# A six-sublayer decoder block on eight cores: loads in a new order, biases as diagonals, and several reorderings of keys and values

## The chip, the cores and the metric

The kernel runs on the eight cores of one Trainium2 chip. Each core computes one sequence of the batch by the same program and shares nothing with the others, so the cores differ only in their data and in how their clocks and transfers happen to fall. A core has five engines that run their own instruction streams and wait for one another on semaphores: TensorE (PE in the rows; PEld is its weight load), VectorE (DVE), ScalarE (ACT), GpSimd (POOL) and SyncE (SP, which here only starts transfers). The metric is the device time of the slowest core, in microseconds, as a median over runs.

## The reference

Every core takes x (128 tokens of width 128, float32) and a context of 120 tokens, and adds six sublayers to x in turn, each on a plain layer norm of x (the last two attention-like ones with details as below):

```
x = x + linear_attention(norm(x))            # elu(q)+1, elu(k)+1, 16 heads of 8; biases bq, bk, bv, bo
x = x + cross_attention_0(ctx, norm(x), mask)  # 16 heads of 64; keys of ctx and of x itself; out layer norm
x = x + experts(norm(x))                     # router (bias br), sigmoid, top 8 of 32, gate*up, plus a shared expert
x = x + retention(norm(x))                   # rotated q, k; silu on q, k, v; decay mask; group norm
x = x + cross_attention_1(ctx, norm(x))      # 8 heads of 64; the keys of ctx are rotated
x = x + ternary_ffn(norm(x))                 # weights made -1, 0, 1 by a threshold; gelu; two rms norms
```

In linear attention KV = sum over tokens of elu1(k) v, and the output is (q KV) / (q sum(k) + 1e-6), projected by Wo. Nothing else of it matters here.

## The kernel before, in words

The program is written out by hand for each engine: no scheduler moves anything, and the order of the instructions in the source is the order on the engine. All activations are one tile of 128 by 128, and the sublayers follow one another strictly, since each needs the sum before it. Within a sublayer PE makes projections from hT (the normalised x, transposed), VectorE and ScalarE carry PSUM banks to SBUF, and PE goes on.

**Loads.** SP starts x, ctx, a one-row bias tensor, the mask twice, the tail of the `lin` weights, then the values, queries and output weights of the first cross attention (`xat0`), and after them everything else in the order of use. ScalarE's queue starts `con` (identity and vectors), the q, k, v weights of `lin`, the block mask, and the keys' weights of `xat0`. All pieces of a tensor are column ranges of one wide DRAM tensor.

**The head** (linear attention up to the first cross attention's hT). VectorE takes the statistics of x (L809 to L814), GpSimd raises the variance to the power -0.5, VectorE writes xn (L850), PE transposes it (L365), VectorE copies hT (L856), and PE projects (L387, L353). The biases bk and bv enter as a matmul of a row of ones with the bias row (L388, L349). `k_n`, `q_n`, `k_f`, `q_f` are the elu steps on VectorE, with the exponentials on ScalarE; `kv_b` holds KV and the sums of k; `den` is the denominator; `o_T` the quotient; the matmul `psum<-lin_sb,o_T` is the projection by Wo. The context is normalised beside it (`cst`, `cag`, `crstd`, `cn`) and turned (L394) into `c0T`, from which PE makes the context's keys and values. `hT` of the first cross attention is written at L964.

**Filler.** Matmuls of a tile of ones, `psum<-warm_b` by `keep_warm(columns, bank)`, are put where PE would else stand still; their results are never read.

```
            keep_warm(5 * BANK, 6)
            pe.wait_ge(s["ln_var"], FEED + 1)
            keep_warm(7 * BANK, 6)
            turn_h(FEED, 0)
```

**Attention** (`cross(a, ...)`, a = 0 and 1) works in units of four heads. `guard(u)` makes rounded scores from `aq_r` and `ak_r`, VectorE takes their maxima, `scores(u)` makes the exact ones from `aq` and `ak`, `take_off(u)` subtracts the maxima, ScalarE exponentiates into `p_c` (context) and `p_l` (own tokens), `weigh(u)` multiplies by the values, `sums(u)` makes the denominators, ScalarE turns them into `inverse` by a logarithm and an exponential, VectorE multiplies (`o_t`), and `project(u)` applies the output weights. Between the two attentions GpSimd rotates the second attention's context keys: two products into `kx` and a sum into `ak` (L1436, L1440).

**Experts, retention, last layer.** The experts run from the router's matmul (`psum<-moe_sb,hT`) to the last matmul of `experts_out` (L685). In retention VectorE rotates q and k, ScalarE applies SiLU to the kept and rotated halves and to the values (`r_v`, in two halves), and PE makes the scores in two groups (L709, L721).

## Time and profile before

| | before |
|---|---|
| median of 3 runs | 105.99 us (105.98 to 106.02) |
| the profiled execution | 105.07 us |
| span of its slowest core (core 5) | 103.5 us |
| spans of the eight cores | 98.8 to 103.5 us |
| PE busy, of the slowest core's span | 94.5 us (91%) |
| VectorE, ScalarE, GpSimd busy | 55.5, 54.0, 17.8 us |

The span runs from the first to the last instruction of a core; the profiled execution's time is 1.57 us longer than its slowest span. PE's busy share contains its filler. The profile also tells the clock that TensorE was granted, as a share of its full 2.4 GHz: 1.00 or 0.50 in any stretch that does not cross a change.

### The profile page before, as it was taken

How to read it: one execution, taken by the hardware profiler on the slowest of the kernel's cores; microseconds unless marked ns; L12 is line 12 of the kernel's file. 1: busy time of each engine (PE TensorE's matmuls, PEld its weight loads, DVE VectorE, ACT ScalarE, POOL GpSimd, SP SyncE). 2: the span in 40 equal slices, each digit the busy share in tenths (PEclk: the TensorE clock that was granted, in tenths of full speed). 3: DMA queues.
4: the chain of work that ended last, by engine and by line, in shares of the span. 5: the costliest groups of instructions: out<-in, count | busy, mean ns of one | idle time of the engine just before them, and what ended most of it. 6: DMA issues, size and time to landing. Idle time of an engine off the chain costs nothing.

```text
span 103.5 us, 2301 instructions; the slowest of 8 cores (98.8 to 103.5 us)
## 1 busy us (share of the span) xinstructions
PE 94.5 (91%) x732; PEld 70.2 (68%) x732; DVE 55.5 (54%) x170; ACT 54.0 (52%) x122; POOL 17.8 (17%) x26
## 2 busy tenths in 40 slices
PE   4959999999999999978999998999999889988990
PEld 1326697797678687838999973958843766763670
DVE  4356213169777596555488993692474385034241
ACT  0504136974695477836477807089121644585480
POOL 5222002640153600192000001003100100400000
PEclk9999557999999999996699999999999999999997
DMA  1799999999999710000000000000000000000000
GB/s 34 131 266 216 253 385 362 303 311 305 312 353 338 252 40 0 0 6 0 0 3 0 0 0 6 0 0 0 6 0 0 0 3 0 3 0 9 0 0 25
DMA packets 2601, 10.15 MB, mean 98 GB/s; under 512 B 292, under 2 KB 1181, under 8 KB 1949
## 3 DMA queue, kind: packets, MB, share of 16 engines
q1 hardware_dynamic: 2013, 9.13, 27.9%
q10 hardware_dynamic: 576, 0.87, 4.1%
q8 instruction: 6, 0.10, 0.4%
q14 instruction: 6, 0.05, 0.2%
HBM read 9.94 MB, written 0.07 MB: 97 GB/s over the span
## 4 chain that ended last, share of the span: by engine, by line
PE 68%; DVE 10%; issue 6%; ACT 6%; DMA 5%; SPq 1%; DVEq 1%; ACTq 0%
PE psum L335 37%; DMA bias_sb<-bias 5%; PE psum L564 4%; PE psum L520 3%; PE psum L506 3%; PE psum L509 2%; PE psum L489 2%; PE psum L741 2%; PE psum L353 2%; PE psum L573 2%; PE psum L659 2%; PE psum L359 2%; DVE o_t L804 2%; PE psum L541 2%; DVE t_lt L897 1%
## 5 line engine op out<-in xcount | busy, mean ns | idle before, releaser
L335 PE MATMUL psum<-warm_b 128*128 128x512 bf16 (+2 forms) x65 | 18.6, 417 | 2.1 <-DVE warm_b L829 1.5
L335 PEld LDWEIGHTS psum<-warm_b 128*128 128x128 bf16 x65 | 6.6, 106 | 8.4 <-issue 4.6
L1156 ACT ACT_TABLE_LOAD x8 | 10.3, 1283 | 3.1 <-DVE v L843 3.0
L335 PE MATMUL psum<-hT,moe_sb 128*128 128x128 f32 x66 | 9.6, 312 | 0.0
L335 PEld LDWEIGHTS psum<-hT,moe_sb 128*128 128x128 f32 x66 | 9.2, 226 | 0.0
L1427 POOL TENSOR_TENSOR p_s<-p_c,p_l 128x512 f32<-128x512 f32 x4 | 5.1, 1276 | 16.7 <-ACT p_l L1257 13.1
L921 DVE TENSOR_REDUCE nmax<-psum 128x4 f32<-128x992 f32 x6 | 7.1, 1188 | 1.2 <-PE psum L489 1.2
L804 DVE TENSOR_TENSOR o_t<-psum,inverse 128x128 f32<-128x128 f32 x12 | 2.9, 286 | 8.1 <-ACT inverse L1269 8.1
L335 PEld LDWEIGHTS psum<-hT,xat_sb 128*128 128x128 f32 x48 | 5.6, 191 | 1.4 <-issue 1.3
L335 PE MATMUL psum<-hT,xat_sb 128*128 128x128 f32 x48 | 6.1, 280 | 0.2 <-DVE hT L1120 0.2
L1318 ACT ACTIVATE arena<-psum,con_sb 128x128 f32<-128x128 f32 x16 | 4.6, 369 | 2.7 <-PE psum L335 2.7
L804 DVE TENSOR_TENSOR arena<-psum,rows_sb 128x512 f32<-128x512 f32 (+1 forms) x7 | 4.0, 610 | 3.5 <-PE psum L721 2.1
L995 DVE SCALAR_TENSOR_TENSOR arena<-psum,con_sb,arena 128x128 f32<-128x128 f32 x16 | 4.7, 344 | 2.2 <-PE psum L335 1.5
L1400 POOL TENSOR_TENSOR wv_lo<-xat_sb,wv_hi 128x512 fp32r<-128x512 f32 x3 | 3.8, 1271 | 9.6 <-ACT wv_hi L1204 9.6
L564 PE MATMUL psum<-p_c,v_c 120*64 120x128 f32 x48 | 5.0, 281 | 0.3 <-DVE o_t L804 0.2
L506 PE MATMUL psum<-aq,ak 64*120 64x128 f32 x48 | 5.2, 289 | 0.0
L564 PE MATMUL psum<-p_l,v_l 128*64 128x128 f32 x48 | 4.8, 272 | 0.0
L506 PEld LDWEIGHTS psum<-aq,ak 64*120 64x120 f32 x48 | 3.6, 179 | 1.9 <-issue 1.9
L509 PE MATMUL psum<-aq,ak 64*128 64x128 f32 x48 | 4.7, 272 | 0.0
L1254 ACT ACTIVATE p_c<-psum,mcol 120x512 f32<-120x512 f32 x4 | 2.7, 683 | 3.5 <-PE psum L520 3.5
L804 DVE TENSOR_TENSOR diag<-con_sb,nmax 128x512 fp32r<-128x512 f32 x6 | 4.2, 693 | 0.6
L520 PE MATMUL psum<-diag,ones_r 128*128 128x512 f32 x12 | 4.4, 446 | 0.1
(239 smaller groups left out, 193.4 us busy)
## 6 DMA issues: line engine op xcount, KB each, us to landing
xat_sb<-xat SPq DMA_DIRECT2D x3, 512.0 KB, 10.2
ret_sb<-ret SPq DMA_DIRECT2D x1, 1536.0 KB, 24.5
xat_sb<-xat SPq DMA_DIRECT2D x1, 1280.0 KB, 12.3
moe_sb<-moe SPq DMA_DIRECT2D x1, 1104.0 KB, 15.2
down_sb<-down SPq DMA_DIRECT2D x1, 1088.0 KB, 21.2
moe_sb<-moe SPq DMA_DIRECT2D x1, 1024.0 KB, 17.6
rows_sb<-rows SPq DMA_DIRECT2D x1, 568.0 KB, 10.5
xat_sb<-xat ACTq DMA_DIRECT2D x1, 512.0 KB, 7.9
```

The lines of the kernel that those rows point to most:

```text
L335: return mm(out, w, m, start=True, stop=True)
L506: mm(bank(b + h, rows=slice(0, S2))[:, i * S:(i + 1) * S], ak[half, p, 0:S2], aq[half, p, :], start=(i == 0), stop=False, skip_group_check ...
L509: mm(bank(b + h)[:, (2 + i) * S:(3 + i) * S], ak[half, p, S2:KEYS], aq[half, p, :], start=False, stop=False, skip_group_check=True)
L520: last = mm(split(bank(b + h), 2), ones_r[:], wide(m[:, 2 * h * S:2 * (h + 1) * S], 2), start=False, stop=True, skip_group_check=True)
L564: last = mm(weighed_in(a, u, i)[half, :], v[a][:, 4 * u + 2 * i + h, :], p[u % 2][0:rows_, at:at + S], start=((i == 0 or u == units - 1) a ...
L804: return V.tensor_tensor(out, a, b, ALU.mult)
L921: V.tensor_reduce(out, src, AX_X, ALU.max, negate=True).then_inc(s["at_max"], 1)
L995: V.scalar_tensor_tensor(out=out, in0=up, scalar=b, in1=g, op0=ALU.add, op1=ALU.mult)\
L1156: A(warm[:, at:at + 1], ones_f[0:1, 0:1], func)
L1318: A(si[:, j, i * S:(i + 1) * S], bank(1 + j % 2)[:, i * S:(i + 1) * S], ACT.Silu, bias=vec("bg", 4 * j + i)).then_inc(s["mo_silu"], 1)
L1400: P.tensor_tensor(wv_lo[:, at], part(tile, table, "v", i * BANK, BANK), wv_hi[:, at].bitcast(F32), ALU.subtract).then_inc(s["wv_lo"], 1)
L1427: P.tensor_tensor(p_s[:], p_c[u % 2][:], p_l[u % 2][:], ALU.add).then_inc(s["at_added"], 1)
```

## The change

It consists of independent parts. (1) Every piece that is loaded alone becomes a DRAM tensor of its own; `xat0`'s keys move from ScalarE's queue to SP's, ahead of its values and queries; the mask (both rows in one transfer) and the tail of `lin` move to ScalarE's queue; the bias row is gone. (2) The biases bk, bv, bo, br come as vectors within `con`; VectorE multiplies the identity by each (`diagonal`), and PE adds ones times that diagonal, ahead of the projection. (3) VectorE's and PE's order in the head is new: hT before the context's statistics, a shorter elu for k, the exponents of k and the values first on ScalarE, and less filler. (4) The `inverse` tile has two buffers. (5) GpSimd's rotation of the second attention's keys waits for the router weights (`mo_w`). (6) In retention ScalarE's SiLU of rotated k stands ahead of that of the values, and PE's order follows. (7) In the second attention keys are projected ahead of queries, VectorE copies the second group's rounded keys, VectorE instead of GpSimd makes the sum `p_s`, and the last unit's denominators come from one sum `p_t`. (8) Less filler ahead of three norms.

```
             load(x[:], x_d, "x_in")
             load(cx[:], ctx_d, "ctx_in")
-            load(bias[:], bias_d, "bias_in")
-            for at in (0, HD):
-                load(mrow8[at:at + 1, :], mask_d, "mask_in")
-            piece(lin, lin_d, LIN, "wo", "experts", "block_in")
-            piece(xat0, xat0_d, XAT0, "v", "v", "v0_in")
...
+            piece(xat0, "xat0_k", "k0_in")
+            piece(xat0, "xat0_v", "v0_in")
+            piece(xat0, "xat0_q", "q0_in")
...
-            keep_warm(BANK + 2 * S, 6)
+            lay_bias(bank(2, D), b_k, 1)
+            keep_warm(2 * S, 6)
             turn_h(LINEAR, 0)
+            lay_bias(bank(7, D), b_v, 2)
+            keep_warm(S, 6)
...
-            keep_warm(4 * BANK, 6)
+            keep_warm(3 * BANK + 2 * S, 6)
             turn_h(RETENTION, 0)
...
-            pe.wait_ge(s["re_vs"], 1)
-            pe.wait_ge(s["re_krot"], 2)
-            kept_scores((4, 5))
             pe.wait_ge(s["re_qrs"], 1)
             pe.wait_ge(s["re_krs"], 1)
             rotated_scores(0)
+            pe.wait_ge(s["re_vs"], 1)
+            kept_scores((4, 5))
...
-            keep_warm(4 * BANK, 5)
+            keep_warm(3 * BANK + 2 * S, 5)
             turn_h(XATT1, 1)
...
-            keep_warm(7 * BANK, 6)
+            keep_warm(5 * BANK, 6)
             turn_h(FEED, 0)
...
+            def diagonal(out, column):
...
+                V.tensor_scalar(out[:], ident[:, 0:out.shape[1]], column, None, ALU.mult).then_inc(s["diagonal"], 1)
...
-                queries_keys(0)
-                if a == 1:
-                    queries_keys(1, "q")
-                    guard(0)
-                    queries_keys(1, "k")
-                else:
+                if a == 0:
+                    queries_keys(0)
                     queries_keys(1)
                     guard(0)
+                else:
+                    queries_keys(0, ("k", "q"))
+                    queries_keys(1, "k")
+                    guard(0)
+                    queries_keys(1, "q")
...
-                    if n:
-                        act.wait_ge(s["at_normed"], pair_no(a, 2 * u))
+                    if n >= 2:
+                        act.wait_ge(s["at_normed"], 2 * (n - 1))
...
-                    for k, done in ((ak_r, "at_k_r"), (ak, "at_k_out")):
-                        A(k[:, n:2 * n, S2:KEYS], split(bank(5, n * S), n), ACT.Copy).then_inc(s[done], 1)
+                    A(ak[:, n:2 * n, S2:KEYS], split(bank(5, n * S), n), ACT.Copy).then_inc(s["at_k_out"], 1)
...
             rotated(0, "q")
+            rotated(1, "k")
             retained(0, 7)
-            rotated(1, "k")
             retained(1, 1)
...
+            pool.wait_ge(s["mo_w"], 1)
             for i, name in ((0, "cosX"), (1, "sinX")):
```

The first place is PE in the head, from the first bias on. Before (`bias_sb` is the bias row, `cn` the normalised context):

```order
L387 MATMUL psum<-lin_sb,hT 128x128 [waits lin_in,bias_in,h_ok]
L388 MATMUL psum<-bias_sb,ones_f 128x128
L353 MATMUL psum<-hT,lin_sb 128x128
L387 MATMUL psum<-lin_sb,hT 128x128
L388 MATMUL psum<-bias_sb,ones_f 128x128
L394 MATMUL psum<-con_sb,cn 128x120 [waits cx_norm]
L345 MATMUL psum<-x_sb,con_sb 128x128
L349 MATMUL psum<-bias_sb,ones_f 128x128
L335 MATMUL psum<-warm_b 128x512
L335 MATMUL psum<-warm_b 128x128
L335 MATMUL psum<-v,k_f 128x129 [waits la_vf,la_kf]
L335 MATMUL psum<-warm_b 128x512
```

And of the change (`b_k`, `b_v` are the diagonals):

```order
L353 MATMUL psum<-b_k,ones_f 128x128 [waits diagonal]
L337 MATMUL psum<-warm_b 128x256
L369 MATMUL psum<-con_sb,xn 128x128 [waits ln_norm]
L353 MATMUL psum<-b_v,ones_f 128x128 [waits diagonal]
L337 MATMUL psum<-warm_b 128x128
L357 MATMUL psum<-lin_sb,hT 128x128 [waits lin_in,h_ok]
L357 MATMUL psum<-lin_sb,hT 128x128
L357 MATMUL psum<-hT,lin_sb 128x128
L337 MATMUL psum<-warm_b 128x512
L337 MATMUL psum<-v,k_f 128x129 [waits la_vf,la_kf]
L347 MATMUL psum<-x_sb,con_sb 128x128
L402 MATMUL psum<-con_sb,cn 128x120 [waits cx_norm]
```

The bias matmuls now stand ahead of the projections, the wait for `bias_in` is gone, and between the projections and KV only 512 filler columns are left; the turn of the context and the residual stand behind KV.

The second place is VectorE over the same stretch. Before:

```order
L850 TENSOR_SCALAR xn<-x_sb,ag,rstd 128x128 [waits ln_rstd]
L852 BN_STATS cst<-cx 120x6 [waits ctx_in]
L853 BN_AGGR cag<-cst 120x2 [waits v_link]
L854 TENSOR_SCALAR crstd<-cag 120x1 [waits v_link]
L856 COPY hT<-psum 128x128 [waits ln_turned]
L860 TENSOR_SCALAR gk<-con_sb 128x1 [waits con_in]
L860 TENSOR_SCALAR gk<-con_sb 128x1
L861 TENSOR_SCALAR gk<-con_sb 128x1
L863 TENSOR_SCALAR cn<-cx,cag,crstd 120x128 [waits cx_rstd]
L866 TENSOR_SCALAR k_n<-psum 128x128 [waits la_k]
L868 TENSOR_SCALAR q_n<-psum,con_sb 128x128 [waits la_q]
L871 TENSOR_SCALAR k_n<-k_n 128x128 [waits la_kexp]
```

And of the change:

```order
L844 TENSOR_SCALAR b_k<-con_sb 128x128 [waits con_in]
L844 TENSOR_SCALAR b_v<-con_sb 128x128
L852 TENSOR_SCALAR xn<-x_sb,ag,rstd 128x128 [waits ln_rstd]
L853 TENSOR_SCALAR gk<-con_sb 128x1
L855 COPY hT<-psum 128x128 [waits ln_turned]
L857 BN_STATS cst<-cx 120x6 [waits ctx_in]
L860 TENSOR_SCALAR k_n<-psum 128x128 [waits la_k]
L862 BN_AGGR cag<-cst 120x2 [waits v_link]
L864 TENSOR_SCALAR q_n<-psum,con_sb 128x128 [waits la_q]
L866 SCALAR_TENSOR_TENSOR k_f<-psum,k_n 128x128 [waits la_kexp]
L869 TENSOR_SCALAR cn<-cx,cag,crstd 120x128 [waits cx_rstd]
L871 TENSOR_SCALAR q_n<-q_n 128x128 [waits la_qexp]
```

Two diagonals stand ahead of xn, the context's statistics behind hT, and `k_f` follows its exponential directly, while `cn` moved behind `k_f`.

The third place is GpSimd between the two attentions. Before (`kx` are the rotated halves of the second attention's context keys):

```order
L1388 TENSOR_TENSOR resb<-res,rows_sb 128x128 [waits rows_in,res_ok]
L1436 TENSOR_TENSOR kx<-kx,rows_sb 128x480 [waits cx_k1_out] x2
L1440 TENSOR_TENSOR ak<-kx 128x4x120 [waits cx_k1_cos,cx_k1_sin]
L1388 TENSOR_TENSOR resb<-res,rows_sb 128x128 [waits ln_norm]
L1400 TENSOR_TENSOR wv_lo<-xat_sb,wv_hi 128x512 [waits wv_hi]
```

And of the change:

```order
L1396 TENSOR_TENSOR resb<-res,rows_sb 128x128 [waits rows_in,res_ok]
L1445 TENSOR_TENSOR kx<-kx,rows_sb 128x480 [waits mo_w,cx_k1_out]
L1445 TENSOR_TENSOR kx<-kx,rows_sb 128x480 [waits cx_k1_out]
L1449 TENSOR_TENSOR ak<-kx 128x4x120 [waits cx_k1_cos,cx_k1_sin]
L1396 TENSOR_TENSOR resb<-res,rows_sb 128x128 [waits ln_norm]
```

The order is the same; the first product now waits for the experts' router weights.

## Rows read from the trace of the kernel before

**Rows 1.** All cores: span, mean granted TensorE clock

```profile
core 4: 98.8 us, clock 1.000
core 5: 103.5 us, clock 0.944
```

**Rows 2.** PE by stretches, core 5: us, PE busy (matmuls), clock, DMA share, GB/s

```profile
6.50:9.95 3.45, 2.72 (x15) 1.00 1.00 231
9.95:16.78 6.83, 6.83 (x29) 0.50 1.00 325
...
44.10:47.50 3.40, 2.20 (x12) 1.00 0.02 5
47.50:50.91 3.41, 3.41 (x18) 0.50 0.00 0
```

**Rows 3.** Timeline of the head, core 5: start, length, engine, line, operation

```profile
5.29 0.45 PE L365 MATMUL psum<-con_sb,xn 128*128 128x128 f32 x1
...
6.51 0.29 DVE L856 COPY hT<-psum 128x128 f32<-128x128 f32 x1
...
7.23 0.46 PE L387 MATMUL psum<-lin_sb,hT 128*128 128x128 f32 x2 [1.07 <-DMA bias_sb<-bias]
...
18.21 0.41 DVE L964 TENSOR_SCALAR hT<-psum,gk,con_sb 128x128 f32<-128x128 f32 x1 [0.72 <-PE psum L365]
```

**Rows 4.** Timeline of the head, core 4

```profile
6.36 0.46 PE L387 MATMUL psum<-lin_sb,hT 128*128 128x128 f32 x2 [0.75 <-DMA lin_sb<-lin]
6.50 0.42 DVE L863 TENSOR_SCALAR cn<-cx,cag,crstd 120x128 f32<-120x128 f32 x1 [0.38 <-POOL crstd L1410]
...
7.34 0.29 DVE L866 TENSOR_SCALAR k_n<-psum 128x128 f32<-128x128 f32 x1 [0.41 <-PE psum L388]
...
8.14 0.23 DVE L871 TENSOR_SCALAR k_n<-k_n 128x128 f32<-128x128 f32 x1
...
8.47 0.29 DVE L873 SCALAR_TENSOR_TENSOR k_f<-psum,k_n 128x128 f32<-128x128 f32 x1
...
9.39 0.44 PE L335 MATMUL psum<-v,k_f 128*128 128x129 f32 x2
...
10.38 0.46 PE L353 MATMUL psum<-q_f,kv_b 128*128 128x128 f32 x2 [0.22 <-DVE kv_b L880]
...
12.35 0.39 PE L353 MATMUL psum<-lin_sb,o_T 128*128 128x128 f32 x2
...
15.16 0.41 DVE L964 TENSOR_SCALAR hT<-psum,gk,con_sb 128x128 f32<-128x128 f32 x1 [0.57 <-PE psum L365]
```

**Rows 5.** DMA issues, core 5: KB, us from issue to landing

```profile
lin_sb<-lin ACTq DMA_DIRECT2D x1, 192.0 KB, 4.5
```

**Rows 6.** Timeline of the experts, core 4: router and last output matmuls

```profile
43.97 0.38 PE L353 MATMUL psum<-moe_sb,hT 128*128 128x32 f32 x2 [0.55 <-DVE hT L983]
...
55.79 1.10 PE L685 MATMUL psum<-down_sb,arena 128*128 128x128 f32 x8
```

**Rows 7.** The same on core 5

```profile
47.01 0.38 PE L353 MATMUL psum<-moe_sb,hT 128*128 128x32 f32 x2 [0.54 <-DVE hT L983]
...
60.46 1.10 PE L685 MATMUL psum<-down_sb,arena 128*128 128x128 f32 x8
```

**Rows 8.** Timeline ahead of the experts, core 5

```profile
43.59 2.35 POOL L1436 TENSOR_TENSOR kx<-kx,rows_sb 128x480 f32<-128x480 f32 x2 [7.49 <-ACT kx L1300]
...
44.90 1.12 DVE L825 TENSOR_SCALAR xn<-res,ag,rstd 128x128 f32<-128x128 f32 x1 [0.70 <-ACT rstd L1163]
```

**Rows 9.** Timeline of retention and of the second attention, core 5

```profile
70.39 0.58 ACT L1348 ACTIVATE r_v<-psum 128x512 f32<-128x512 f32 x1
...
84.45 0.50 PE L489 MATMUL psum<-ak_r,aq_r 64*128 64x256 f32 x4 [0.47 <-ACT ak L1278]
```

**Rows 10.** Timeline ahead of the last layer, core 5

```profile
95.81 0.35 DVE L825 TENSOR_SCALAR xn<-res,ag,rstd 128x128 f32<-128x128 f32 x1
...
96.53 0.27 PE L365 MATMUL psum<-con_sb,xn 128*128 128x128 f32 x1
```

More of the change, by code:

```diff
@@ L193, in build_program @@
         nmax = sb("nmax", [128, 2, 4])
-        ln_sum, inverse = sb("ln_sum", [128, 2 * S]), sb("inverse", [128, 2 * S])
+        ln_sum, inverse = sb("ln_sum", [128, 2 * S]), [sb(f"inverse{i}", [128, 2 * S]) for i in range(2)]
         diag = [sb(f"diag{i}", [S, 4, S], F32R) for i in range(2)]
@@ L345, in lay, with lay_bias @@
                 return mm(out, ident, what, start=start, stop=False, skip_group_check=True)
-            def lay_bias(out, name, start=True):
-                return mm(out, ones_f[0:1, :], part(bias, BIAS, name), start=start, stop=False, skip_group_check=True)
+            def lay_bias(out, what, n, start=True):
+                pe.wait_ge(s["diagonal"], n)
+                return mm(out, ones_f[:], what[:], start=start, stop=False, skip_group_check=True)
             def add_to(out, w, m):
@@ L415, in _, with context_keys @@
             one(bank(3, 1, slice(0, S2)), mrow[0:1, :], ones_b[0:1, 0:1]).then_inc(s["mask_col"], 1)
-            def context_keys(g):
-                for i in range(4):
+            lay_bias(bank(0, D), b_o, 3, start=False)
+            def context_keys(g, some=range(4)):
+                for i in some:
                     last = one(bank(5 + g)[:, i * S2:(i + 1) * S2], part(xat0, XAT0, "k", (4 * g + i) * 128, 128), c0T[:])
-                last.then_inc(s["cx_k0"], 1)
+                    if i == 3:
+                        last.then_inc(s["cx_k0"], 1)
             def context_values(i, b):
@@ L859, in _ @@
-            for a in range(2):
-                V.tensor_scalar(gk[:, a:a + 1], vec(f"g_l{a}"), (1 + EPS) ** -0.5, None, ALU.mult)
-            V.tensor_scalar(gk[:, 2:3], vec("bq"), 1.0, None, ALU.add)
+            dve.wait_ge(s["ctx_in"], 16)
+            V.bn_stats(cst[:, 0:6], cx[:]).then_inc(s["v_link"], 1)
+            links[0] += 1
+            dve.wait_ge(s["la_k"], 1)
+            V.tensor_scalar(k_n[:], bank(2, D), 0.0, None, ALU.min).then_inc(s["la_kneg"], 1)
+            dve.wait_ge(s["v_link"], links[0])
@@ L866, in _ @@
-            V.tensor_scalar(k_n[:], bank(2, D), 0.0, None, ALU.min).then_inc(s["la_kneg"], 1)
-            dve.wait_ge(s["la_q"], 1)
-            V.tensor_scalar(q_n[:], bank(1, S), vec("bq"), 0.0, ALU.add, ALU.min).then_inc(s["la_qneg"], 1)
-            for n, done in ((k_n, "la_kexp"), (q_n, "la_qexp")):
-                dve.wait_ge(s[done], 1)
-                link(V.tensor_scalar(n[:], n[:], -1.0, 1.0, ALU.add, ALU.add))
-                if n is k_n:
-                    V.scalar_tensor_tensor(out=k_f[:], in0=bank(2, D), scalar=1.0, in1=k_n[:], op0=ALU.add, op1=ALU.max)\
-                        .then_inc(s["la_kf"], 1)
@@ L875, in _ @@
-            V.scalar_tensor_tensor(out=q_f[:], in0=bank(1, S), scalar=gk[:, 2:3], in1=q_n[:], op0=ALU.add, op1=ALU.max)\
-                .then_inc(s["la_qf"], 1)
+            dve.wait_ge(s["la_qexp"], 1)
+            link(V.tensor_scalar(q_n[:], q_n[:], -1.0, 1.0, ALU.add, ALU.add))
             block = part(lin, LIN, "block")
@@ L884, in _ @@
             mul(o_T[:], bank(2, S), den[:]).then_inc(s["la_o"], 1)
+            diagonal(b_r, vec("br"))
+            for a in range(2):
+                V.tensor_scalar(gk[:, a:a + 1], vec(f"g_l{a}"), (1 + EPS) ** -0.5, None, ALU.mult)
             def ternary(i, name, steps):
@@ L1444, in _ @@
             low_h(2)
-            added(1)
     return nc
@@ L1525, in _layout @@
     out["ffn"] = pack(FFN, NFFN, up=a["L1_ffn_w_up"].T, down=pairs(a["L1_ffn_w_down"].T))
+    for name, (whole, table, first, last) in PIECES.items():
+        out[name] = np.ascontiguousarray(out[whole][:, table[first][0]:sum(table[last])])
+    for whole in ("lin", "xat0", "moe"):
+        del out[whole]
     return out
```

157 lines of the change are left out of this document (82 added, 75 removed).

## Prediction

> **What bounds the kernel now.** I read the cores first, then PE's stretches, then the timelines of the places that the change touches. The slowest core, 5, has a span of 103.5 us, core 4 one of 98.8 [rows 1], though all run the same program. The stretches of PE say where the 4.7 us lie: core 5 has two in which the granted clock is 0.50, the lower of the two levels (1.2 GHz instead of 2.4), 6.83 us from 9.95 and 3.41 us from 47.50 [rows 2]; core 4's mean clock is 1.000, so it has none. Ahead of each fall PE was busy for 2.72 of 3.45 us and 2.20 of 3.40 us; within the low stretches it is busy throughout.
>
> What they cost is read by setting the same pieces of work beside each other on both cores. From the first projection (L387) to the first cross attention's hT (L964) core 4 takes 15.16 - 6.36 = 8.80 us and core 5 18.21 - 7.23 = 10.98 [rows 3, 4]: the first low stretch costs 2.18. From the router's matmul to the last output matmul of the experts core 4 takes 55.79 - 43.97 = 11.82 and core 5 60.46 - 47.01 = 13.45 [rows 6, 7]: the second costs 1.63. The rest of the 4.7 us is a first projection that starts 0.87 us later on core 5, and small change. Elsewhere the sublayers follow one another strictly, so an edit pays only where it shortens what the next hT waits for, or where it changes the clock. PE's busy share tells nothing, since filler counts in it.
>
> The sum is made against the profiled execution: 105.07 us, which is the span of 103.5 and 1.57 around it. The median of the runs is 105.99, 0.92 above it; I take the difference over to the median. About 0.2% (0.2 us) is what a measurement of this kernel can tell from no change.
>
> **a. Where the head starts: -0.63.** On core 5 the first projection starts at 7.23, and what it waited for last is the bias row's DMA [rows 3]. The row is gone. Next late are the weights and hT. On core 4 the weights ended the wait, at 6.36 [rows 4]; on core 5 the 192 KB of q, k, v weights take 4.5 us from their issue [rows 5], so they too should be there by 6.1 to 6.4. hT: the transposition starts at 5.29 and takes 0.45, but the copy starts at 6.51 only [rows 3], since the context's statistics are ahead of it on VectorE; with hT first it may start near 5.85 and end near 6.15, and PE starts near 6.3. I take 6.6, between this and 7.23, since the first cross attention's key weights now sit early in SP's queue and share the DMA engines with these weights, whose share is already 1.00 there [rows 2]. Bounds: 0 (weights not before 7.23) and -0.9 (6.3).
>
> The diagonals are two more VectorE passes ahead of xn. Passes of 128 by 128 take 0.23 to 0.29 us [rows 4], in the time in which VectorE otherwise waits for GpSimd's power; that wait covers them, and without it they cost some 0.5. The nearest row for such a pass beside GpSimd is cn at 0.42 on core 4 [rows 4]; if the diagonals take as long and end after the power, I put the loss at up to 0.2, within the bounds.
>
> **b. The head's chain: -0.9.** Full-clock lengths are read on core 4 [rows 4]. From L387 at 6.36 to the KV matmul at 9.39 are 3.03 us. `k_n` waits at 7.34 for the bias matmul (L388) behind its projection; with the bias laid ahead, it comes about 0.4 earlier. The extra pass over `k_n` (8.14, then 8.47 for the next: 0.33) is gone. `k_f` ends at 8.76, and KV starts at 9.39, behind filler and queue of PE: with 512 filler columns and nothing else ahead, some 0.5 of these 0.63 go. Together -1.2. Given back: `cn` and the q steps move behind `k_f` on VectorE, so q_f and the quotient's parts come later than today's 10.38 - 9.39 = 0.99 after KV; with two more passes of 0.23 to 0.29 it is about 1.5 (+0.5). The Wo matmul (12.35) now has three key matmuls ahead of it instead of four (-0.2). Net -0.9. Bounds: -0.3 (cn and q end the chain anyway) and -1.3 (nothing given back).
>
> **c. xn ahead of the experts: -0.77.** On core 5 this xn takes 1.12 us from 44.90, so it ends at 46.02; GpSimd's two products into `kx` run from 43.59 to 45.94 [rows 8], and end just before. The xn of the same shape ahead of the last layer takes 0.35 [rows 10]. With GpSimd's products waiting for the router weights (`mo_w`) they no longer stand beside it: 0.35 - 1.12 = -0.77, on the path, since PE waits for hT behind it. The Trainium skill ("SBUF — State Buffer", section on who interferes with whom) says that a VectorE tensor_scalar or copy in its two-port modes and GpSimd share a pair of ports, which whoever is first holds for its whole instruction; the trace agrees, 1.12 against 0.35, and the rule speaks against any product moved beside such an instruction. What the moved work costs: behind `mo_w` VectorE's instructions in the experts are mostly sums and products with one operand in PSUM, and that they are not held is what I assume; if they are, the bound is the whole of GpSimd's work, rival 4. I take nothing. The new wait has only GpSimd's own sum into `ak` and `resb` behind it, which are needed at the second attention, whose guard stands at 84.45 [rows 9].
>
> **d. The second low stretch goes: -1.63.** The fall at 47.50 on core 5 follows a stretch with PE busy 2.20 of 3.40 us [rows 2], and the hole in it is PE waiting for this xn, in which it stands idle; core 4 does not fall. With 0.77 of the idle time gone I expect the fall to fail to come. Bounds: -1.63 [rows 6, 7] and 0.
>
> **e. The first low stretch stays: 0.** In the head there is less filler, but also less time; PE's share before the fall was 2.72 of 3.45 us [rows 2], and nothing in the change fills it. Bounds: -2.18 if it goes; a loss if the stretch lengthens, rival 5.
>
> **f. Retention: +0.15.** The values' SiLU takes 0.58 [rows 9], and the rotated k now stands ahead of it: the rotated scores come earlier, the values later. They are needed for the product after the scores, so some of that may appear: 0 to +0.5; I take 0.15.
>
> **g. The second attention: -0.05.** The guard's matmul (L489) at 84.45 waits for ScalarE's `ak` copy [rows 9]. Keys first, and VectorE making the rounded copy, take one copy off ScalarE, but the queries come later. The sum `p_s` goes from GpSimd to VectorE, and the extra sum `p_t` comes (one pass, about 0.3 by [rows 4]) against two matmuls that it saves. A second `inverse` saves a wait for its buffer. Bounds -0.3 and +0.3.
>
> **h. Filler: -0.23.** Ahead of the last layer xn is done at 95.81 + 0.35 = 96.16, the transposition on PE (L365) starts at 96.53 [rows 10]; 0.37 later, with filler ahead of it that is now 1024 columns shorter. Part of the 0.37 is the signal's own way; between 0 and -0.37 I take -0.23. The trims ahead of the two other norms are smaller, and I take them at 0.
>
> Sum: -0.63 - 0.9 - 0.77 - 1.63 + 0.15 - 0.05 - 0.23 = -4.06: the profiled execution near 101.0, the median 105.99 - 4.06 = 101.9.
>
> **The rivals.**
> 1. The second low stretch stays (d is 0): 101.9 + 1.63 = 103.5. For it: xn is shorter, but PE still stands idle for it, and the trims of filler take activity away elsewhere. Against it: core 4 does without.
> 2. Neither low stretch: 101.9 - 2.18 = 99.7. For it: core 4 shows that the head can run without a fall. Against it: the change gives less filler in the head.
> 3. The head gives nothing, because the q, k, v weights land late beside the keys' weights, or because den and q now end the chain: a and b fall out, 101.9 + 1.53 = 103.4. For it: the DMA share is at 1.00 there [rows 2]. Against it: core 4 had its weights at 6.36 [rows 4].
> 4. GpSimd's rotation holds VectorE in the experts, as it held xn: its two products run 2.35 us [rows 8], 1.18 each, and the sum behind them has the size of one, so up to 3.53, and 101.9 + 3.5 = 105.4. For it: the row of xn. Against it: another kind of instruction on VectorE.
> 5. The slower one: the clock. Less filler makes PE less busy ahead of the first fall and behind it, so the low clock comes and stays on into the matmuls of the first cross attention, which are dense. The full-clock terms (a, b, c, f, g, h) are worth -2.43. Its two stretches on core 5 cost 3.81 us today, over 10.24 us, that is 0.37 per us, since part of the work does not wait for PE; where all of it does, an us at half the clock costs 0.5. The change is lost from a cost of 3.81 + 2.43 = 6.24, that is from 12.5 us of low clock at 0.5. With 13.66 us (twice 6.83), all of it on dense matmuls, it is 105.99 - 2.43 + 6.83 - 3.81 = 106.6. For it: the head loses most of its filler, and core 5's fall comes there already. Against it: the head also has less time to stand idle in. In a sentence by itself: the Trainium skill ("TensorE: Matmul & The Clock Gate", Part 1) says that the throttled clock is the default and activity is what releases it, which speaks against every trim here; the trace shows the two levels, 1.00 and 0.50 [rows 2].
>
> **How the numbers follow.** My forecast 0.48 (its own range 101.2 to 103.0, from the bounds of a, b, f, g); rival 1 0.17; rival 2 0.14; rival 3 0.08; rival 4 0.04; rival 5 0.09. The range of 99.6 to 104.2 takes in the forecast and rivals 1 and 3 and most of rival 2 and leaves out rivals 4 and 5 and about 0.05 of rival 2. Rivals 1 to 4 are all faster than before by over 0.2%; the ends of rival 4 (its bound is the whole product) give 0.01 to no change. So faster 0.90, same 0.01, slower 0.09.
>
> **What the changed profile would show.** (a) The first projection starts near 6.6 and its wait no longer ends with the bias. (b) KV starts about 1.8 us after it at full clock (3.03 on core 4 before). (c) xn ahead of the experts takes 0.35, and GpSimd's products stand inside the experts, with VectorE's durations beside them unchanged. (d) No 0.50 clock after 40 us on the slowest core; one 0.50 stretch of about the same length in the head (e). (g, h) the guard's wait ends with VectorE or ScalarE as long after hT as before; the last transposition less than 0.37 behind xn. The prediction is wrong if a core shows more low clock than before, if the weights end the first wait after 7, or if VectorE's instructions in the experts end with GpSimd's.

## The result

The changed kernel takes 103.55 us in the median (103.20 to 103.98), against 105.98 before in the same session: a ratio of 0.976 (95% interval 0.974 to 0.978), or -2.4 us. The forecast was 101.9, with 99.6 to 104.2. The direction and this range hold, but the forecast's own range of 101.2 to 103.0 does not: the wide one holds because it took in rivals 1 and 3, at 103.5 and 103.4. The gain is 0.6 of what was forecast, and it does not come from where most of the work of the change lies.

The profiled execution took 103.20, with a slowest span of 101.1 on cores 1 and 6. Medians and ranges below are over all executions of a run; the ratios, each against the kernel before in the same session, leave out executions in which one die ran longer and at a lower clock than the other, or which took over 1.5% more than the kernel's fastest, and where only one is left no ratio is given.

The cores of the changed kernel (span, mean granted clock):

```profile
core 1: 101.1 us, clock 1.000
core 3: 98.9 us, clock 0.993
core 6: 101.1 us, clock 1.000
```

Here the two slowest cores have a clock of 1.000, which in [rows 1] was that of the fastest. To see where the time went, compare the moments at which VectorE finishes each sublayer's hT (start plus length). Core 5 of the kernel before; its first cross attention's hT is in [rows 3]:

```profile
46.58 0.29 DVE L983 COPY hT<-psum 128x128 f32<-128x128 f32 x1 [0.55 <-PE psum L365]
63.87 0.29 DVE L1054 COPY hT<-psum 128x128 f32<-128x128 f32 x1 [0.55 <-PE psum L365]
79.77 0.41 DVE L1120 TENSOR_SCALAR hT<-psum,gk,con_sb 128x128 f32<-128x128 f32 x1 [0.56 <-PE psum L365]
96.91 0.29 DVE L1137 COPY hT<-psum 128x128 f32<-128x128 f32 x1 [0.75 <-PE psum L365]
```

Core 1 of the changed kernel:

```profile
18.28 0.41 DVE L969 TENSOR_SCALAR hT<-psum,gk,con_sb 128x128 f32<-128x128 f32 x1 [1.26 <-PE psum L369]
45.92 0.29 DVE L988 COPY hT<-psum 128x128 f32<-128x128 f32 x1 [0.55 <-PE psum L369]
61.58 0.29 DVE L1059 COPY hT<-psum 128x128 f32<-128x128 f32 x1 [0.55 <-PE psum L369]
77.80 0.41 DVE L1125 TENSOR_SCALAR hT<-psum,gk,con_sb 128x128 f32<-128x128 f32 x1 [0.56 <-PE psum L369]
94.50 0.29 DVE L1142 COPY hT<-psum 128x128 f32<-128x128 f32 x1 [0.55 <-PE psum L369]
```

| stretch on the slowest core | before | after | measured | forecast |
|---|---|---|---|---|
| start to hT of the first cross attention (a, b, e) | 18.62 | 18.69 | +0.07 | -1.53 |
| to hT of the experts (c) | 28.25 | 27.52 | -0.73 | -0.77 |
| to hT of retention (d) | 17.29 | 15.66 | -1.63 | -1.63 |
| to hT of the second attention (f) | 16.02 | 16.34 | +0.32 | +0.15 |
| to hT of the last layer (g, h) | 17.02 | 16.58 | -0.44 | -0.28 |

The sum is -2.41, the whole difference. c and d, both from one added wait on GpSimd, are the gain; the head, in which parts 1 to 3 of the change were made, gives nothing on the slowest core. Two groups of rows say why. Core 3, at full clock (TensorE's and VectorE's timeline, then the loads with KB and us to landing):

```profile
6.68 0.68 PE L357 MATMUL psum<-lin_sb,hT 128*128 128x128 f32 x4 [0.20 <-DVE hT L855]
8.48 0.46 PE L337 MATMUL psum<-v,k_f 128*128 128x129 f32 x2 [0.68 <-DVE k_f L866]
10.02 0.46 PE L357 MATMUL psum<-q_f,kv_b 128*128 128x128 f32 x2 [0.75 <-DVE q_f L876]
11.36 0.29 DVE L797 TENSOR_TENSOR o_T<-psum,den 128x128 f32<-128x128 f32 x1 [1.18 <-ACT den L1199]
13.16 0.46 PE L357 MATMUL psum<-lin_sb,o_T 128*128 128x128 f32 x2 [1.24 <-DMA lin_sb<-lin_out]
```

```profile
lin_sb<-lin_out ACTq DMA_DIRECT2D x1, 80.0 KB, 9.5
lin_sb<-lin_groups ACTq DMA_DIRECT2D x1, 64.0 KB, 7.1
```

The chain up to KV is as fast as forecast (1.80 us). But o_T is done at 11.65 and Wo starts at 13.16, behind `lin_out`, the tail of `lin`, which was moved to the end of ScalarE's queue. On four of the eight cores `kv_b` waits as well, 0.25 to 1.20 us, for `lin_groups`, the block mask ahead of it on that queue. Core 7:

```profile
9.64 0.29 DVE L875 TENSOR_SCALAR kv_b<-lin_sb,psum 128x128 f32<-128x128 f32 x1 [1.20 <-DMA lin_sb<-lin_groups]
```

Core 1 shows the second reason (timeline, then PE by stretches with its busy time and clock):

```profile
7.24 1.19 PE L357 MATMUL psum<-lin_sb,hT 128*128 128x128 f32 x4
9.66 0.77 PE L337 MATMUL psum<-v,k_f 128*128 128x129 f32 x2 [0.38 <-DVE k_f L866]
11.35 0.77 PE L357 MATMUL psum<-q_f,kv_b 128*128 128x128 f32 x2 [0.29 <-DVE q_f L876]
14.51 0.65 PE L357 MATMUL psum<-lin_sb,o_T 128*128 128x128 f32 x2
```

```profile
9.60:13.20 3.60, 3.25 (x12) 2.68 (x13) 1.57 (x7) 1.47 (x6) 0.65 (x2) 1.00 1.01 328
```

The same matmuls take 0.77 instead of 0.46, and 1.19 instead of 0.68: this core runs at the lower of the two levels, although the stretch says clock 1.00. Every core starts there, in the kernel before too: the first six filler matmuls of 512 columns take 2.72 us on each, 0.45 apiece, where ten of them take 2.50, 0.25 apiece, at full clock later (core 3, at 89.31). The clock in the rows shows the later falls, from 1.00 to 0.50, and not this start, so a mean clock of 1.000 does not say that a core had no low stretch. Where the low start lasts beyond KV I call it a late start. Cores 1, 4 and 6 are still in it when Wo starts (14.51, 14.33, 14.18), and come so late that they never wait for `lin_out`; core 5 leaves it by 10.9 and then waits 0.51 for `lin_out`. The Trainium skill ("TensorE: Matmul & The Clock Gate", "Seeing it yourself") says that the recorded clock events have been seen to be unreliable; this case agrees, and the durations of equal matmuls are the test.

### The profile page after: what moved, and what is told of

It is laid out like the page before. It is cut to its first block, busy times and chain, and to the rows that moved or that the text cites. A ratio compares the mean times of both kernels' runs of the same rounds, so it can differ in the third digit from the quotient of the medians.

```text
span 101.1 us, 2286 instructions; the slowest of 8 cores (98.9 to 101.1 us)
## 1 busy us (share of the span) xinstructions
PE 91.8 (91%) x722; PEld 69.1 (68%) x722; DVE 56.6 (56%) x177; ACT 53.5 (53%) x121; POOL 16.7 (16%) x25
## 4 chain that ended last, share of the span: by engine, by line
PE 63%; DVE 13%; issue 7%; ACT 7%; DMA 5%; ACTq 1%; DVEq 1%
PE psum L337 33%; DMA lin_sb<-lin_qkv 5%; PE psum L557 4%; PE psum L519 3%; PE psum L357 3%; PE psum L505 3%; DVE arena L797 3%; PE psum L566 2%; PE psum L508 2%; PE psum L488 2%; PE psum L734 2%; PE psum L653 2%; PE psum L363 2%; PE psum L715 1%; PE psum L369 1%
## 5 line engine op out<-in xcount | busy, mean ns | idle before, releaser
L337 PE MATMUL psum<-warm_b 128*128 128x512 bf16 (+2 forms) x59 | 16.3, 404 | 1.7 <-DVE warm_b L822 1.5
L337 PEld LDWEIGHTS psum<-warm_b 128*128 128x128 bf16 x59 | 5.9, 105 | 7.5 <-issue 4.3
L337 PE MATMUL psum<-hT,moe_sb 128*128 128x128 f32 x66 | 8.0, 277 | 0.0
L337 PEld LDWEIGHTS psum<-hT,moe_sb 128*128 128x128 f32 x66 | 7.6, 192 | 0.0
L1435 POOL TENSOR_TENSOR p_s<-p_c,p_l 128x512 f32<-128x512 f32 x3 | 3.8, 1277 | 10.4 <-ACT p_l L1266 8.0
L1445 POOL TENSOR_TENSOR kx<-kx,rows_sb 128x480 f32<-128x480 f32 x2 | 2.4, 1205 | 14.8 <-DVE w L1037 14.8
```

The source lines that it names most:

```text
L337: return mm(out, w, m, start=True, stop=True)
L1435: P.tensor_tensor(p_s[:], p_c[u % 2][:], p_l[u % 2][:], ALU.add).then_inc(s["at_added"], 1)
```

## The experiments

**Filler back in the head.**

```
-            keep_warm(2 * S, 6)
+            keep_warm(BANK + 2 * S, 6)
             turn_h(LINEAR, 0)
             lay_bias(bank(7, D), b_v, 2)
-            keep_warm(S, 6)
+            keep_warm(BANK, 6)
```

> The changed kernel with the head's filler of before put back: 768 columns instead of 256 ahead of the turn of hT, 512 instead of 128 behind it. Theory (the trimmed filler left TensorE at the lower clock, where it is from the first matmul on, and the records do not show that start): on every core the first projection's four matmuls take about 0.68 us together and not 1.19, as they did on cores 0, 2, 3 and 7 of the changed kernel and on all cores of the kernel before. hT of the first cross attention comes at 16.4 to 17.4 us on all cores instead of up to 18.8, and the median falls by 1.0 to 1.5 us to 102.0 to 102.5. A later low stretch of 3.41 or 6.83 us may still come. Rival (the filler is not what decides, the start differs by chance from run to run): three or four cores still project at 1.19 us, the time stays at 103.5 within 0.4. Second rival (the filler is on the path): the first projection starts later than 7.24 us and the time rises by 0.2 to 0.5.

103.78 us, ratio 0.981 (0.973 to 0.989): no gain. All eight cores are now at full clock by the end of the first projection. But they then stand and wait, and three of them fall to the lower clock for 6.83 us, one for 3.41. Core 6 (timeline, then stretches):

```profile
14.34 0.77 PE L357 MATMUL psum<-lin_sb,o_T 128*128 128x128 f32 x2 [1.77 <-DMA lin_sb<-lin_out]
```

```profile
10.30:13.75 3.45, 1.90 (x13) 1.61 (x13) 1.06 (x7) 0.99 (x4) 0.21 (x1) 1.00 0.99 315
13.75:20.57 6.82, 6.23 (x17) 4.09 (x18) 1.35 (x5) 3.58 (x7) 2.10 (x3) 0.50 1.01 341
```

PE stands idle for 1.77 us ahead of Wo, from 12.57 on, and 1.18 of them lie in the stretch ahead of the fall, in which PE is busy for only 1.90 of 3.45 us. So the theory of the slow start was right about the clock and wrong about the time: with the load late, a start in time gains nothing.

**Both small loads early.** `lin_groups` and `lin_out` go to SP's queue, ahead of the keys.

```
             load(cx[:], ctx_d, "ctx_in")
+            piece(lin, "lin_groups", "groups_in")
+            piece(lin, "lin_out", "block_in")
             piece(xat0, "xat0_k", "k0_in")
...
-            piece("lin_groups", "groups_in")
-            piece("lin_out", "block_in")
```

> The changed kernel with two small loads, the block mask (lin_groups) and the tail of lin (lin_out), moved from ScalarE's queue to SP's ahead of the first cross attention's keys. Theory: on cores at full clock the Wo matmul waits for lin_out (13.16 on core 3, with o_T done at 11.65, and 13.30 on core 5 with o_T done at 12.52), because its rows of 640 bytes stand behind SP's 512 KB pieces. Early, Wo follows the third key matmul: hT of the first cross attention comes 0.5 to 1.2 us earlier on such cores. On the cores at the lower clock (1, 4, 6) o_T is done at 13.3 and lin_out there already, so they gain nothing, and they are the slowest: the median changes by less than 0.4 us. Rival (the 144 KB ahead of the keys delay k0, v0, q0 and the DMA engines are the bound): the first key matmuls or the first context values wait, and the time rises by up to 0.5.

100.76 us, ratio 0.948 (0.940 to 0.956), which is 2.8 us below the changed kernel: far more than expected, and the sentence that the slowest cores gain nothing was wrong. That sentence was read from one execution, whose slowest cores started late. In the changed kernel's three other executions the slowest cores, at 101.4 to 101.9 us, have mean clocks of 0.941 to 0.966, so there it was falls that set the time. With the loads early, KV to Wo (start to start) is 3.35 to 3.37 us on seven cores of the profiled execution; the eighth has a fall, and none a late start. In the slowest of the other executions (103.00) a single core came at 101.0, with clock 0.992.

**Only the added wait, on the kernel before.**

```
+            pool.wait_ge(s["mo_w"], 1)
             for i, name in ((0, "cosX"), (1, "sinX")):
```

> The kernel before with one addition: GpSimd's rotation of the second attention's keys waits for the router weights (part 5 of the change alone). Theory (this part carries the whole gain of the change, and the head gives nothing): xn ahead of the experts takes 0.35 instead of 1.12, hT of the first cross attention to hT of the experts takes 27.5 instead of 28.25 us on all cores, and no core has a second low stretch in 44 to 51 us, which cost 1.63 us: 105.98 - 0.73 - 1.63 = 103.6. Rival (the second low stretch went because of the other parts): 105.98 - 0.73 = 105.25, with cores at 0.50 clock near 44 to 51 us. A second rival (products beside the experts hold VectorE): router to the last output matmul takes more than 11.82 at full clock.

103.67 us, ratio 0.981 (0.976 to 0.986): this one line gives what all eight parts give together. hT to hT of the experts is 27.5 on all cores, that of retention 15.66 to 15.67, and no core falls between 20 and 95 us. Core 4:

```profile
44.55 0.34 DVE L825 TENSOR_SCALAR xn<-res,ag,rstd 128x128 f32<-128x128 f32 x1 [0.70 <-ACT rstd L1163]
45.89 0.38 PE L353 MATMUL psum<-moe_sb,hT 128*128 128x32 f32 x2 [0.54 <-DVE hT L983]
50.53 2.37 POOL L1437 TENSOR_TENSOR kx<-kx,rows_sb 128x480 f32<-128x480 f32 x2 [14.77 <-DVE w L1032]
57.72 1.10 PE L685 MATMUL psum<-down_sb,arena 128*128 128x128 f32 x8
```

From the router to the last matmul are 11.83 us, as on core 4 in [rows 6] (11.82): the moved products hold nobody there.

**Retention in its old order.**

```
-            rotated(1, "k")
             retained(0, 7)
+            rotated(1, "k")
             retained(1, 1)
```

(and on PE the scores of heads 4 and 5 ahead of the rotated ones again).

> The changed kernel with retention in the order of before: ScalarE's SiLU of the first values ahead of that of rotated k, and the scores of heads 4 and 5 ahead of the first rotated scores. Theory (ScalarE stood idle for 0.5 us ahead of rotated k, and the first values' SiLU of 0.58 filled that hole): hT of retention to hT of the second attention takes 16.02 instead of 16.34 us, the time falls by 0.3 to 103.2. Rival (the 0.32 comes from the wait on values in PE's order alone, or is given back later): no change within 0.2.

103.41 us (101.47 to 113.27), ratio 0.965 (0.954 to 0.977) from two executions. The head differs from execution to execution by more than the effect, so the stage decides: hT to hT is 16.02 to 16.04 on all eight cores, 0.3 less. ScalarE on core 1, first of the changed kernel, then of this one:

```profile
66.42 0.62 ACT L1351 ACTIVATE arena<-arena 128x512 f32<-128x512 f32 x1
67.56 0.63 ACT L1351 ACTIVATE arena<-arena 128x512 f32<-128x512 f32 x1 [0.53 <-DVE arena L794]
68.10 1.07 ACT L1356 ACTIVATE r_v<-psum 128x512 f32<-128x512 f32 x2
```

```profile
62.92 0.62 ACT L1352 ACTIVATE arena<-arena 128x512 f32<-128x512 f32 x1
63.44 0.59 ACT L1357 ACTIVATE r_v<-psum 128x512 f32<-128x512 f32 x1
64.07 0.63 ACT L1352 ACTIVATE arena<-arena 128x512 f32<-128x512 f32 x1
64.60 0.58 ACT L1357 ACTIVATE r_v<-psum 128x512 f32<-128x512 f32 x1
```

Rotated k comes from VectorE; ScalarE stands idle 0.53 us for it in the new order, and both values stand behind it: from the first row shown to the end of the second value are 2.75 us, against 2.26 in the old order. ScalarE's order and PE's were put back together, so what share each has in the 0.3 is not shown.

**Early loads and old retention.**

> The two small loads early (lin_groups and lin_out on SP's queue ahead of the keys) and retention in the order of before, together, on the changed kernel. Theory (the two act on different stages and add up): hT of the first cross attention near 14.6 to 15.2 us on most cores, hT of retention to hT of the second attention 16.02 instead of 16.34, and the median 0.3 below that of the early loads alone (100.76), near 100.4. Rival (0.32 less in a later stage shifts where the clock falls and costs it again): the same time as the early loads alone within 0.2.

100.12 us, ratio 0.943 (0.933 to 0.952). The stage takes 16.02 to 16.04 again; the median is 0.6 below the early loads alone, from a different session, so the 0.3 is shown by the stage and only not contradicted by the time.

**The same with the head's filler.**

> As the run with early loads and retention's old order, and with the head's filler of before put back (768 columns ahead of hT's turn, 512 behind it). Theory (filler makes the start at the lower clock end in time on every core, and with the loads early there is no hole behind KV any more for the clock to fall in): no core projects at 1.19 us, no low stretch behind 8 us, all spans within 1 us of each other, and the slowest core is what the fastest is otherwise: 99.8 to 100.2. Rival (the filler delays the first projection by 0.3 us, and a late start of the full clock has become rare anyway): 0 to 0.4 above the same kernel without it.

99.48 us (99.37 to 100.48), ratio 0.943 (0.936 to 0.951), the same ratio as without the filler. The median is 0.6 below that run's in the same session, but its executions (99.09 to 102.83) overlap with these, so a gain in the usual execution is not shown. What differs is the worst one: without the filler one of six took 102.83, with two cores at 100.7 and 100.8; with it no core of any execution spans more than 98.5, and none of the profiled one projects at 1.19. Against the theory, two cores still fall near 11.0 for 3.41 us in the execution of 100.48.

**Early loads without the added wait.**

```
-            pool.wait_ge(s["mo_w"], 1)
```

> The changed kernel with the two small loads early, and without GpSimd's wait for the router weights, so that the rotation of the second attention's keys stands beside xn of the experts again. Theory: xn ahead of the experts takes 1.1 instead of 0.35, hT of the first cross attention to hT of the experts 28.25 instead of 27.5, and some cores have the low stretch near 42 to 48 us of 3.41 us that costs 1.6: 100.76 + 0.75 + 1.63 = 103.1. Rival (the low stretch depends on more than this hole): 100.76 + 0.75 = 101.5.

101.78 us, ratio 0.961 (0.952 to 0.971), 1.0 above the early loads. xn is long again, and two of eight cores fall behind it. Core 2 (timeline; stretches):

```profile
40.03 2.36 POOL L1444 TENSOR_TENSOR kx<-kx,rows_sb 128x480 f32<-128x480 f32 x2 [7.47 <-ACT kx L1308]
41.34 1.13 DVE L820 TENSOR_SCALAR xn<-res,ag,rstd 128x128 f32<-128x128 f32 x1 [0.70 <-ACT rstd L1170]
```

```profile
40.50:43.90 3.40, 1.92 (x12) 1.18 (x11) 1.56 (x3) 0.97 (x4) 3.09 (x3) 1.00 0.00 0
43.92:47.33 3.41, 3.41 (x18) 3.41 (x18) 1.31 (x8) 2.79 (x7) 0.00 (x0) 0.50 0.00 0
```

The stage to the experts' hT is 28.28 to 28.32 us on all cores, the next one 17.29 on the two that fall. The time is nearer to the rival's 101.5 than to the theory's 103.1: a long xn does not always bring a fall, and the cores that fall are not always the slowest.

**Only `lin_out` early.** As the run with both loads early, with `lin_groups` left on ScalarE's queue.

> The changed kernel with only lin_out (80 KB) moved to SP's queue ahead of the keys; lin_groups (64 KB) stays on ScalarE's queue. Theory (lin_out is the load that PE waits for longest, 0.5 to 1.24 us ahead of Wo, and that hole is what lets the clock fall): most of the gain of both, 101 to 101.5. Rival (lin_groups matters as much, since kv_b waits for it at 9.2 us and its delay stands ahead of everything): half of the gain, 102 to 102.5, with KV to Wo above 3.6 us on cores where kv_b waits for lin_groups.

100.55 us, ratio 0.947 (0.938 to 0.956): all of the gain. All spans of the profiled execution are 96.9 to 97.6. Core 3 (loads; PE):

```profile
lin_sb<-lin_out SPq DMA_DIRECT2D x1, 80.0 KB, 4.5
lin_sb<-lin_groups ACTq DMA_DIRECT2D x1, 64.0 KB, 4.7
```

```profile
7.87 0.46 PE L338 MATMUL psum<-v,k_f 128*128 128x129 f32 x2 [0.68 <-DVE k_f L867]
11.23 0.46 PE L358 MATMUL psum<-lin_sb,o_T 128*128 128x128 f32 x2
```

`lin_groups` itself now lands 4.7 instead of 7.1 us after its start, though its own place and start are as before. What changed beside it is that SP's first 512 KB piece starts at 2.43 us instead of 2.05.

**`lin_out` first on ScalarE's queue.** Behind the q, k, v weights, ahead of `lin_groups` and the mask.

> The changed kernel with lin_out (80 KB) kept on ScalarE's queue, but two places earlier, directly behind the q, k, v weights and ahead of lin_groups and the mask: it starts at 2.0 us instead of 3.4 to 3.6. Theory A (its place in time decides): it lands like lin_groups does from there, some 7 us later, near 9 us, so Wo, which can start near 11.3, no longer waits for it: 100.5 to 101.2, as with SP's queue. Theory B (on ScalarE's queue its short rows take turns with SP's rows of 4 KB, whenever it starts): it lands 8 to 9.5 us after its start, near 11 us; a small wait stays on some cores and lin_groups behind it comes later than kv_b wants it: 101.5 to 102.5.

105.37 us, ratio 1.006 (1.002 to 1.010): both theories missed the time, since the loss only changed places. Core 4:

```profile
13.31 0.29 DVE L875 TENSOR_SCALAR kv_b<-lin_sb,psum 128x128 f32<-128x128 f32 x1 [4.55 <-DMA lin_sb<-lin_groups]
```

```profile
lin_sb<-lin_out ACTq DMA_DIRECT2D x1, 80.0 KB, 6.6
lin_sb<-lin_groups ACTq DMA_DIRECT2D x1, 64.0 KB, 10.6
```

`lin_out` lands at 8.6 to 9.8 us instead of 11.7 to 13.5, as theory A had it; `lin_groups` lands at 11.3 to 13.1 instead of 8.6 to 9.5, and `kv_b` wants that one first. Theory B named this delay and priced it too low: `kv_b` waits 2.50 to 4.55 us for it, and all eight cores fall behind the hole.

**Those moves of loads on the kernel before.** Keys to SP in place of the tail of `lin`, the tail to the end of ScalarE's queue.

> The kernel before with only the change's moves of loads that touch its own loads: the keys of the first cross attention go from ScalarE's queue to SP's place of the tail of lin, and the tail of lin goes to the end of ScalarE's queue (the pieces stay column ranges of the wide tensors). Theory (these two moves by themselves make Wo wait): the tail of lin lands after 12.5 us, and on cores at full clock Wo starts later than the 12.1 to 12.35 us of before, with the wait put down to lin's DMA; hT of the first cross attention comes 0.3 to 1 us later, and the median is at or above that of before, 106 to 107. Rival (the kernel before reaches Wo so late that it lands in time, and the cost shows only with the shorter head): no wait for lin's DMA at Wo, no change within 0.4.

105.41 us, ratio 1.004 (0.997 to 1.010): no change, the rival held, and for one more reason than it gave. The tail lands 4.0 to 7.8 us after its start, in time for Wo at 12.09 and 12.29 on the full-clock cores. In this kernel SP starts its first 512 KB piece at 2.87 to 3.14 us, when ScalarE has nearly issued its three. In the changed kernel SP starts it at 2.05, and `lin_out` starts at 3.44.

**The mask back to SP's queue, in the changed kernel.**

```
+            load(mrow8[0:HD + 1:HD, :], mask_d, "mask_in")
             piece(xat0, "xat0_k", "k0_in")
...
-            act.dma_start(mrow8[0:HD + 1:HD, :], mask_d).then_inc(s["mask_in"], 16)
```

> The changed kernel with one transfer moved: the mask (240 bytes) goes from ScalarE's queue back to SP's, ahead of the keys. Its issue takes 0.93 to 1.07 us, so lin_out starts on ScalarE's queue at 2.5 instead of 3.45 us, and SP's first 512 KB piece at 2.5 to 3.4 instead of 2.05. Theory (lin_out is late because SP's big pieces start ahead of it): it lands by 10 us, as the tail of lin did in the kernel before with the two loads moved (issued at 2.4, landed 5.3 to 7.8 us later), Wo does not wait for it, and the time is that of the early loads, 100.5 to 101.5. Rival (whatever is last on ScalarE's queue beside SP's stream lands near 12 to 13 us, as lin_groups did behind lin_out): Wo still waits on the full-clock cores, 102.5 to 104.

100.24 us in the profiled execution; the median of all seven is 102.57 (100.24 to 108.47), and there is no ratio. The trace bears the theory out: SP's keys start at 2.65 to 2.68, `lin_out` at 2.47, it lands 5.8 to 7.5 us later, and KV to Wo is 3.36 to 3.46 us on all eight cores. In each of the seven executions at least four cores span 97.6 us or less, which no core of the changed kernel's four does (98.0 at the least). So it is enough to move a transfer of 240 bytes, whose issue takes ScalarE about a microsecond: `lin_out` then starts 1 us earlier and SP's big pieces 0.6 us later. Which of the two shifts does it was not tried.

**The best of all.** Early loads, old retention, the head's filler, and behind the turn of the context:

```
             tr(bank(4, S2), cn[:], ident[0:S2, 0:S2]).then_inc(s["cx_turned"], 1)
+            keep_warm(2 * BANK, 6)
```

> The fastest kernel so far (early loads, retention's old order, the head's filler of before) and 1024 filler columns more behind the turn of the context, where TensorE stands idle for 0.8 us until q_f. Theory (that hole lets the clock fall near 11 us on two of eight cores in the profiled execution of 100.48): no core has a low stretch behind 8 us, and the executions of 100.1 to 100.5 go, so that the median is 99.2 to 99.5 and the highest under 99.8. Rival (the filler runs into the matmul of the denominators and delays it, or the hole is not what lets the clock fall): KV to Wo rises above 3.36 us, or falls near 11 us are still there.

99.38 us (99.13 to 99.60), ratio 0.951 (0.947 to 0.956). The median is 4.2 us below the changed kernel's; the kernel before had medians of 106.04 and 105.98 in the two sessions. No core of the profiled execution falls between 8 and 95 us, and the spans are 96.5 to 97.1:

```profile
core 1: 97.0 us, clock 1.000
core 3: 97.0 us, clock 1.000
core 6: 97.1 us, clock 1.000
```

KV to Wo stays at 3.36, so the filler fits the hole. That it pays is not shown: the run without it, in another session, is at 99.48, and there the falls near 11 us came on two cores in one of six executions.

## Why the prediction was right and wrong

**c and d: right, in mechanism and size.** xn takes 0.35 on core 1 of the changed kernel too, at 45.02, and GpSimd's products run at 51.00 (2.36), beside VectorE's passes in the experts:

```profile
45.02 0.35 DVE L818 TENSOR_SCALAR xn<-res,ag,rstd 128x128 f32<-128x128 f32 x1 [0.70 <-ACT rstd L1168]
50.71 1.12 DVE L1000 SCALAR_TENSOR_TENSOR arena<-psum,con_sb,arena 128x128 f32<-128x128 f32 x4
51.00 2.36 POOL L1445 TENSOR_TENSOR kx<-kx,rows_sb 128x480 f32<-128x480 f32 x2 [14.77 <-DVE w L1037]
```

These four passes, most of them beside GpSimd, take 1.12 us, and the same four take 1.12 without it on core 4 of the kernel before: not held, rival 4 falls. That the second low stretch hangs on this hole was an inference from two cores. The profiled executions bear it out: in the three kernels without the wait the stage to hT of retention takes 17.29 us on four of eight cores (the kernel before), none (its loads moved) and two (early loads without the wait), and in the eleven with it on none of 88. So the wait takes the fall away; why the long xn brings it on some cores only stays open. The kernel before's slowest core was one of the four, so d came in full.

**a: wrong on the slowest core.** The bias row's wait went, and six of the eight cores start at 6.1 to 6.8, as forecast. But cores 1 and 4 start at 7.24 and 7.05, and not for the weights, the bound that I gave: hT is late, because x itself lands late (VectorE's statistics start at 4.26 on core 1, against 3.28 on core 6) and because the transposition takes 0.45 at the lower clock, where core 3 takes 0.30. On core 6, as slow as core 1 in the end, it was the weights: it starts at 6.80, and the last 0.53 of that is a wait for them. The diagonals take 0.28 each and end 0.5 us before xn starts, but they are not free: GpSimd's power beside them takes 0.65 or 0.66 us on seven of the eight cores, and 0.55 on all eight of the kernel before, and xn waits for it. That 0.1 us is within the 0.2 that I allowed.

**b: the step that failed.** Of -0.9, the part up to KV came (1.80 us instead of 3.03, -1.2), and the part that was given back was 0.4, once `lin_out` was early (KV to Wo 3.36 instead of 2.96). From the first projection to the end of hT that is 8.44 us (core 1 with both loads early) against 9.21 on core 4 of before: -0.77. What failed is the sentence that Wo would come 0.2 earlier since it stands behind three key matmuls instead of four. That read the order of PE's own queue and took the load for granted, although the tail of `lin` had been moved to the end of another queue, and no term of the sum priced that move. On core 3 Wo waited 1.24 us for it, and on core 7 `kv_b` 1.20 for the load ahead of it. The move by itself did no harm to the kernel before; it did with the mask's transfer ahead of it and with SP's big pieces starting at 2.05. Falls go with these holes: behind KV 11 of 24 cores fall in the three profiled executions with `lin_out` at the end of ScalarE's queue and late, 4 of 48 in the six that have it in time with no filler added behind KV, and all 8 where `lin_groups` came late instead. The rival with a gainless head had the number, 103.4, and named the wrong loads.

**e: wrong.** The stretch did not stay; it was replaced. I took core 4's mean clock of 1.000 for no low stretch, and so had no term for the low start that every core has. In the profiled execution of the changed kernel three cores have no fall at all and the lower clock from the start up to Wo, three others a fall of 3.41 us near 11 to 12.7. The slowest core pays about as much as before, by coincidence. Rival 5 saw this, that less filler would keep the clock low, and had the bill too high. What decides whether a core's start ends early stays open: with the filler no core of three profiled executions of the changed kernel's variants was late, without it one to four of eight in some executions and none in others. But the kernel before with its loads moved, which has all its filler, had three late cores as well.

**f, g, h.** f was mis-sized: +0.32 for +0.15, since I counted only the values' own 0.58 and not ScalarE's idle 0.53. g: from hT to the statistics of the sum is 13.61 us on core 1 (78.21 to 91.82), and was 13.85: -0.24 for -0.05. It does not come from the terms that I named: the sum `p_s` takes 0.69 on VectorE where GpSimd took 1.28, but the last `o_t` starts 12.32 us after hT, and did so after 12.22 before. The gain lies behind it, 1.29 us instead of 1.63 from there to the statistics; its cause was not tried. h: right, L369 starts 0.14 behind xn:

```profile
93.60 0.35 DVE L818 TENSOR_SCALAR xn<-res,ag,rstd 128x128 f32<-128x128 f32 x1
94.09 0.30 PE L369 MATMUL psum<-con_sb,xn 128*128 128x128 f32 x1
```

## What to carry to other kernels

When a chain is made shorter, look up for each of its waits when the load behind it lands; a load that was never late becomes the bound. Small loads that the chain waits for (64 and 80 KB here) belong ahead of the big pieces in time, and in the order in which they are wanted, also where the big pieces are on another queue. Look at filler last: it gained nothing while a load held TensorE up, and once the load came in time the usual execution was the same with and without it, and only the worst one of six was better with it.

## What the runs showed of the hardware

A small load on one queue is delayed by big ones on another. In the changed kernel and the two variants that leave its loads alone, 80 KB at the end of ScalarE's queue landed 8.1 to 10.5 us after their start, beside 512 KB pieces on SP's; on SP's queue ahead of these, 3.4 to 4.8 us. Where SP's first big piece had started ahead of the later of ScalarE's two small loads, that load landed at 11.3 to 14.1 us, whether it was `lin_out` or `lin_groups`. Where the later load started 0.2 us ahead of that piece (the mask on SP's queue), it landed 5.8 to 7.5 us after its start. The Trainium skill ("DMA: Bandwidth & Descriptors", "Queues, rings and completion order") says that each DMA engine takes turns between the queues that have work for it, a packet at a time; these times agree with it, though no run here counted the packets.

The mean granted clock of a core can read 1.000 while its matmuls take 0.77 us instead of 0.46 up to 12 us and beyond. Of two cores with a clock of 1.000, one spanned 99.0 and one 101.1.

VectorE's passes beside GpSimd are held or not by their kind: `tensor_scalar` of 128 by 128 from SBUF took 1.12 us beside its products and 0.35 without, while four passes with an operand in PSUM took 1.12 together either way.
